# Attention's turned weights and values in float32 instead of float16 halves

## What was changed

The weight tiles and the values are kept in float32. ScalarE copies a turned bank once, and that copy frees the bank; VectorE no longer reads it. VectorE writes the values straight into their float32 tile. The product of values and weights is one float32 matmul where there were three of float16. ScalarE makes the high half of an expert piece and no longer a scaled copy of it, and the low half moves from GpSimd to VectorE, one step later, at the end of VectorE's step. A value projection now takes neither ScalarE nor GpSimd.

```diff
-        v_hi = [sb(f"v_hi{i}", [P, NT, P], F16) for i in range(2)]
-        v_lo = [sb(f"v_lo{i}", [P, NT, P], F16) for i in range(2)]
+        vals = [sb(f"vals{i}", [P, NT, P]) for i in range(2)]
...
-        wt_hi = sb("wt_hi", [P, NT, 512], F16)
-        wt_lo = sb("wt_lo", [P, NT, 512], F16)
+        wt = sb("wt", [P, NT, 512])
...
 # TensorE, turn
-                wait(pe, wt_split, no - 1)
+                wait(pe, wt_copied, no - 1)
...
 # TensorE, values
-                    pe.wait_ge(proj_split, NPB * h + 3 * g + 3)
-                    pe.wait_ge(wt_split, NBK * h + bank_no(4 * q + 4))
+                    pe.wait_ge(proj_read, NPB * h + 3 * g + 3)
+                    pe.wait_ge(wt_copied, NBK * h + bank_no(4 * q + 4))
                 for b in range(4 * quarter, 4 * quarter + 4):
                     o = max(0, b - 4 * g) * P
-                    for p, (vx, wx) in enumerate(((v_hi, wt_hi), (v_hi, wt_lo), (v_lo, wt_hi))):
-                        last = pe.matmul(p_z[:, o:], vx[parity][:, b, :], wx[:, b, o:], start=(b == 0 and p == 0),
-                                         stop=(b == 4 * g + 3 and p == 2))
+                    last = pe.matmul(p_z[:, o:], vals[parity][:, b, :], wt[:, b, o:], start=(b == 0), stop=(b == 4 * g + 3))
...
 # VectorE, read_projection
-                wait(v, proj_split, no - 1)
                 if what == 2:
                     v.scalar_tensor_tensor(
-                        by_cos[k % 2][:, :].rearrange("p (t e) -> p t e", t=4), p_proj[:, :].rearrange("p (t e) -> p t e", t=4),
+                        vals[parity][:, 4 * b:4 * b + 4, :], p_proj[:, :].rearrange("p (t e) -> p t e", t=4),
...
+                wait(v, proj_split, 2 * NB * h + rotated_before(k - 1))
...
-            def low_halves(h, p, which):
...
+            def piece_low(h, i):
+                v.wait_ge(we_hi_done, h * NT + i + 1)
+                v.scalar_tensor_tensor(we[i % 2][:, 1, :], we_in[i % 2][:, :], WS, we[i % 2][:, 0, :], ALU.mult,
+                                       ALU.subtract).then_inc(we_lo_done, 1)
...
 # VectorE, step
-                behind = lagged(h, i, LAG, prev)
-                if behind:
-                    low_halves(behind[0], behind[2], (0, 1))
...
-                if behind:
-                    low_halves(behind[0], behind[2], (2, 3))
...
                     maximum(h, i)
+                if got := lagged(h, i, 1, prev):
+                    piece_low(got[0], got[2])
...
 # ScalarE
-                if what == 2:
-                    act.wait_ge(proj_read, no + 1)
-                    act.activation(v_hi[parity][:, 4 * b:4 * b + 4, :], by_cos[k % 2][:, :].rearrange("p (t e) -> p t e", t=4),
-                                   ACT.Copy).then_inc(proj_hi_done, 1)
...
-                    act.activation(wt_hi[:, b:b + m, i % 4 * P:(i % 4 + 1) * P],
-                                   p_turn[(bank_no(p) + n) % 2][:, 0:m * P].rearrange("p (j n) -> p j n", j=m), ACT.Copy,
-                                   scale=PS).then_inc(wt_hi_done, 1)
+                    act.activation(wt[:, b:b + m, i % 4 * P:(i % 4 + 1) * P],
+                                   p_turn[(bank_no(p) + n) % 2][:, 0:m * P].rearrange("p (j n) -> p j n", j=m),
+                                   ACT.Copy).then_inc(wt_copied, 1)
...
-                act.activation(we[i % 2][:, 0, :], we_in[i % 2][:, :], ACT.Copy, scale=WS)
-                act.activation(we_in[i % 2][:, :], we_in[i % 2][:, :], ACT.Copy, scale=WS).then_inc(we_hi_done, 1)
+                act.activation(we[i % 2][:, 0, :], we_in[i % 2][:, :], ACT.Copy, scale=WS).then_inc(we_hi_done, 1)
...
 # GpSimd: proj_low of a value projection and piece_low are gone
```

More of the change, by code:

```diff
@@ L44 @@
 WS = 64.0
-PS = 256.0
 ZS = 64.0
@@ L76, in chunk_no, with rotated_before @@
     return sum(len(chunks(i)) for i in TILES[:p])
+def rotated_before(k):
+    return 2 * (k // 3) + min(k % 3, 2)
 def bank_no(p):
@@ L357, in attention_phase @@
         wt_turned = sem("wt_turned")
-        wt_hi_done = sem("wt_hi_done")
-        wt_split = sem("wt_split")
+        wt_copied = sem("wt_copied")
         pv_done = sem("pv_done")
@@ L493, in scores @@
                 if i % 4 == 0 and quarter == 0:
-                    pe.wait_ge(proj_split, NPB * h + 3 * (i // 4) + 2)
+                    pe.wait_ge(proj_split, 2 * NB * h + 2 * (i // 4) + 2)
                 c0 = 512 * quarter
@@ L651, in inverses @@
                 v.scalar_tensor_tensor(diag[:, :, :],
-                                       ident[:, :].rearrange("p (a n) -> p a n", a=1).to_broadcast([P, 4, P]), ZS / PS,
+                                       ident[:, :].rearrange("p (a n) -> p a n", a=1).to_broadcast([P, 4, P]), ZS,
                                        inv_total[:, :].rearrange("p (j a) -> p j a", a=1).to_broadcast([P, 4, P]),
                                        ALU.mult, ALU.mult).then_inc(diag_done, 1)
-            def low_halves(h, p, which):
[L657 to L667, removed]
             def read_z(h, g):
@@ L710, in proj_high @@
                 b, what = k // 3, k % 3
-                if what == 2:
-                    act.wait_ge(proj_read, no + 1)
-                    act.activation(v_hi[parity][:, 4 * b:4 * b + 4, :], by_cos[k % 2][:, :].rearrange("p (t e) -> p t e", t=4),
-                                   ACT.Copy).then_inc(proj_hi_done, 1)
-                else:
+                if what < 2:
                     act.wait_ge(turned_done, 2 * NB * h + 2 * b + what + 1)
@@ L737, in exponentials, with copy_turned @@
                                bias=bias[:, i % 4:i % 4 + 1]).then_inc(exp_done, 1)
-            def high_halves(h, p, which):
+            def copy_turned(h, p, which):
                 i = TILES[p]
@@ L777, in step @@
                 if behind:
-                    high_halves(behind[0], behind[2], (0, 1))
+                    copy_turned(behind[0], behind[2], (0, 1))
                 if i < NT:
@@ L785, in step @@
                 if behind:
-                    high_halves(behind[0], behind[2], (2, 3))
+                    copy_turned(behind[0], behind[2], (2, 3))
                 if i < NT:
@@ L815, in proj_low @@
                 b, what = k // 3, k % 3
[L816 to L821, removed]
+                if what < 2:
+                    pool.wait_ge(proj_hi_done, 2 * NB * h + 2 * b + what + 1)
                     pool.wait_ge(turned_done, 2 * NB * h + 2 * b + what + 1)
@@ L841, in z_low @@
                 pool.tensor_tensor(z_half[:, 1, :], z[:, :], z_half[:, 0, :], ALU.subtract).then_inc(z_split, 1)
[L843 to L846, removed]
             for k in range(NPB):
@@ L861, in step @@
                     z_low(got[0], got[2])
-                if i < NT:
-                    piece_low(h, i)
             heads(pool, step)
```

## The computation

```python
scores = where(causal, q @ k.T / sqrt(128), 0)
max_v = max(abs(scores), -1)
sgn = sign(scores)
attn_w = sgn * exp(sgn * scores - max_v)
attn = attn_w / (sum(abs(attn_w), -1) + 1e-06)
z = attn @ v
out = einsum('bqhd,hdm->bqm', z, W_O) + b_O
```

## The kernel as it stood

| what | value |
|---|---|
| time, median of 3 runs | 3239.12 us (3237.14 to 3240.89) |
| profiled execution: its time, its span | 3241.63 us, 3239.7 us |
| TensorE matmul busy, share of the span | 2608.4 us, 81% |
| VectorE busy | 2206.1 us, 68% |
| ScalarE busy | 1825.1 us, 56% |
| GpSimd busy | 1881.0 us, 58% |
| 1500 to 1800 us (inside attention): TensorE, VectorE, ScalarE, GpSimd busy | 245.31, 241.31, 215.36, 207.18 us of 300 |
| granted TensorE clock there, share of full speed | 0.95 |

### Profiler output for the unedited kernel

How to read it: one execution, slowest core, us unless ns; L and a number is a source line. 1 busy time by engine, 2 the same in 40 slices (tenths; PEclk the granted TensorE clock), 3 DMA queues, 4 the chain that set the end, 5 groups by cost and what they waited for, 6 DMA issues and landing times. The chain is left out here.

```text
span 3239.7 us, 61973 instructions
## 1 busy us (share of the span) xinstructions
PE 2608.4 (81%) x19360; PEld 1583.4 (49%) x19360; DVE 2206.1 (68%) x4306; ACT 1825.1 (56%) x3223; POOL 1881.0 (58%) x1944
## 2 busy tenths in 40 slices
PE   3778887787878888888788787876899899999993
PEld 1344444444444444444444444433344567677772
DVE  3467877877778787787787777865577544444552
ACT  0156776767668667577677676775100344444551
POOL 3366766666667666567676666763111466666662
PEclk9888999999999999899999999988899899999997
DMA  7121121221211212212112121111631688888888
GB/s 174 53 59 51 55 66 41 63 66 43 68 54 52 67 40 63 63 44 68 45 60 63 41 66 62 48 58 42 252 112 48 169 208 195 210 187 203 187 186 220
DMA packets 186160, 312.08 MB, mean 96 GB/s; under 512 B 18112, under 2 KB 119360, under 8 KB 178816
## 3 DMA queue, kind: packets, MB, share of 16 engines
q1 hardware_dynamic: 146784, 210.12, 20.6%
q0 software_dynamic: 37632, 91.25, 14.5%
q10 hardware_dynamic: 1440, 7.23, 0.6%
HBM read 357.28 MB, written 122.70 MB: 148 GB/s over the span
## 5 line engine op out<-in xcount | busy, mean ns | idle before, releaser
L836 POOL TENSOR_TENSOR a<-a,sign 128x512 f32<-128x512 f32 (+3 forms) x640 | 641.1, 1027 | 550.2 <-ACT a L736 538.0
L665 DVE SCALAR_TENSOR_TENSOR wt_lo<-p_turn,wt_hi 128x512 f16<-128x512 f32 (+3 forms) x640 | 370.5, 607 | 368.0 <-ACT wt_hi L747 363.7
L747 ACT ACTIVATE wt_hi<-p_turn 128x512 f16<-128x512 f32 (+3 forms) x640 | 328.5, 542 | 471.6 <-PE p_turn L522 469.8
L522 PE MATMUL p_turn<-ident_a,a 128*128 128x128 f32 x2176 | 365.0, 287 | 82.1 <-DVE wt_lo L665 48.2
L522 PEld LDWEIGHTS p_turn<-ident_a,a 128*128 128x128 f32 x2176 | 269.3, 147 | 220.4 <-issue 97.6
L1422 PE MATMUL p_up<-xd_hi,wd 128*128 128x128 f16 x3840 | 344.9, 221 | 37.1 <-issue 16.8
L1392 POOL DMA_INDIRECT scratch_sum<-y,tok_at x160 | 253.8, 1586 | 195.4 <-ACT y L1461 119.8
L479 PE MATMUL p_proj<-x_hi,w_hi 128*128 128x512 f16 x512 | 221.9, 433 | 154.9 <-DVE by_sin L604 107.7
L1422 PE MATMUL p_up<-xd_lo,wd 128*128 128x128 f16 x1920 | 335.8, 221 | 0.0
L639 DVE TENSOR_REDUCE total<-a 128x1 f32<-128x128 f32 (+15 forms) x256 | 326.6, 1276 | 0.3 <-POOL a L836 0.3
L1422 PEld LDWEIGHTS p_up<-xd_hi,wd 128*128 128x128 f16 x3840 | 303.5, 99 | 45.0 <-issue 28.5
(11 more groups left out here) (184 smaller groups left out, 6377.0 us busy)
## 6 DMA issues: line engine op xcount, KB each, us to landing
wd<-scratch_wsplit SPq DMA_DIRECT2D x160, 1280.0 KB
we_in<-in_wexp SPq DMA_DIRECT2D x256, 160.0 KB, 2.4
scratch_wsplit<-we SPq DMA_DIRECT2D x256, 160.0 KB, 2.2
scratch_z<-z_half SPq DMA_DIRECT2D x64, 256.0 KB, 2.0
zs<-scratch_z SPq DMA_DIRECT2D x16, 1024.0 KB, 13.9
w_in<-in_wqkv SPq DMA_DIRECT2D x16, 768.0 KB, 4.2
sum<-scratch_sum SPq DMA_DIRECT2D x8, 1024.0 KB, 8.2
scratch_sum<-in_zero SPq DMA_DIRECT2D x1, 4352.0 KB, 49.5
```

What stands on the lines that cost most here:

```text
L522: last = pe.transpose(p_turn[s][:, j * P:(j + 1) * P], a[i % 4][:, (b + j) * P:(b + j + 1) * P], ident[:, :])
L665: v.scalar_tensor_tensor(wt_lo[:, b:b + m, cols], p_turn[(bank_no(p) + n) % 2][:, 0:m * P].rearrange("p (j n) -> p j n", j=m), PS, wt_hi[: ...
L747: act.activation(wt_hi[:, b:b + m, i % 4 * P:(i % 4 + 1) * P], p_turn[(bank_no(p) + n) % 2][:, 0:m * P].rearrange("p (j n) -> p j n", j=m) ...
L836: pool.tensor_tensor(a[i % 4][:, cols], a[i % 4][:, cols], sign[i % 4][:, cols], ALU.mult).then_inc(signed_done, 1)
```

## Expected

The prediction took attention to be bound by a loop between TensorE and VectorE, neither full. Some 220 us of TensorE's waits gone, less 114 us of float32 work, gives 106 us: 3133 us, range 3055 to 3215.

## On the chip

Change in run time: +2.2%.

The changed kernel takes 3309.72 us (median of four runs, 3308.26 to 3309.93) against 3238.13 us before: 72 us more, a ratio of 1.0215 (95% interval 1.0188 to 1.0242). The forecast was 3133 us.

What follows compares the result with a forecast made beforehand.

Steps and rivals of the forecast that it cites:

- float32 product: TensorE's values of 16 heads: float32 costs 0.21 us more per 512 columns, over 544 widths 114 us, nearly all on the path.
- The step on the waits: TensorE's waits: with VectorE waiting for no turn, about two thirds of 338 us go, some 220 us.
- 338 us of waits: TensorE idle: 146.5 and 59.9 us ahead of projections, 48.2 us ahead of turns, 83.7 us ahead of values.
- The third of them that was to turn into waits for ScalarE's copies: TensorE: the rest of the 338 us, beyond the 220 us, becomes waits for ScalarE's copies, which still wait for turns.
- The 256 low halves of pieces: VectorE's new work: at no more than 607 ns each, at most 155 us.
- The rival named in the forecast: Projection waits pass to ScalarE, only about 60 us go, 114 us of float32 outweigh them: about 3293 us; slower 0.14.

## Review

### Why the forecast was wrong

The forecast took 220 us of TensorE's waits off and put 114 us of float32 product on; 106 us less was to remain, and 72 us more came. The main cause of the slower time: dropping the halves gave 133 us, and the float32 product alone used up 124 us of that; the pieces' low halves on VectorE, which the sum left out, then cost 77 us. Three steps decide it, two of them wrong.

The float32 product was right in mechanism and nearly in size. With the halves already gone and the pieces left as before, float32 in place of three float16 products took the kernel from 3108.18 to 3232.39 us: 124 us, where 114 were forecast. With the pieces' low halves on VectorE the difference was 143 us.

The step on the waits failed: "about two thirds of the 338 us of waits" were to go, 220 us. They did not go: in the view of the whole span the same four waits of TensorE (for the projection's bank, for the row of inverses ahead of the values, and for the turned bank) came to 349 us before, 304 us in the kernel before without the work on the low halves, and 347 us in the changed kernel. The third of them that was to turn into waits for ScalarE's copies came to 10 us, ahead of the turns. The forecast held that VectorE, once it waits for no turn, reaches the projection's bank early. It does not, and its wait moved. It spent 364 us waiting for high halves before the change and 15 us for absolute values; after it, 485 us for absolute values, which ScalarE makes behind copies that themselves wait for TensorE's turns. TensorE's waits ahead of the projections came to 218 us before, 170 us with only the halves gone, and 237 us in the changed kernel. With the first absolute values put ahead of the copies the changed kernel gave back 43 us, so that order holds a part of it; the rest of the moved wait is not explained by a run.

That leaving out the halves still gave 133 us (3241.36 to 3108.18 us) owes more to something that the forecast did not have: of 139 us between the two profiled spans only 53 us are idle time of TensorE, and 86 us are shorter busy time of as many matmuls, at a granted clock of 0.962 instead of 0.934.

The 256 low halves of pieces were sized (at most 155 us; 199 us measured) and then left out of the sum, without a reason given. That step failed on size, and above all on place. They stood at the end of VectorE's step, between the maximum and the read of the projection's bank, behind VectorE's waits and not in them, and they freed the piece's buffer so late that ScalarE waited 42 us for loads. The move of the low halves to VectorE alone, in the kernel before, cost 93 us (3334.12 us); taking it out of the changed kernel gave 77 us; moving the low halves behind the read, with VectorE's busy time unchanged, gave 88 us (3221.27 us). Without them at that place the changed kernel was 0.3 to 0.6% faster than before, and with them it is 2.1% slower.

The three parts add up: 133 us gained; 124 and 58 us paid for float32 and for the pieces, each alone with the halves gone; and 19 us more when both are there (3309.72 less 3108.18 is 201 us). That makes 68 us more, and 72 were measured: the kernel before took 3238.13 us beside the changed kernel and 3241.36 us beside the parts. Of the 178 us between forecast (106 us less) and outcome (72 us more), 87 are the gain that was too large, 77 the pieces and 10 the float32 product; the rest is the difference between those two times.

The rival named in the forecast had the direction: too few waits go, and the float32 work outweighs them. Its waits ahead of the projections were to pass over to ScalarE, though, and they are still ended by VectorE's reads of the bank. That its 3293 us lie near the 3309.72 us is luck: it had 60 us for the gain, where the halves gave 133 us, and nothing for the pieces, which cost 77 us.

### What to carry to other kernels

A wait that a change takes away from one instruction may be taken up by the next one in the same engine's list: before counting it as gained, follow the later operands back, and see whether they hang on the same producer. Work moved to an engine with idle time comes cheap only where it fills that idle time: ahead of the engine's own waits, and not between them and what others wait for. So look at what the engine waits for right after the new place, and at what is read or freed there; here the place of one operation was worth 88 us, with VectorE's busy time unchanged. And price a product's format and the copies that it saves apart, each with a run of its own, since the two nearly cancelled here (133 us gained, 124 us paid).

### What the hardware showed

TensorE's granted clock was a mean of 0.934 in the kernel before, and 0.962 in the run with only the halves gone. With full and half speed (2.4 and 1.2 GHz) as the only two levels, that is an estimated 13% and 7.6% of the span at half, about 428 and 236 us. A float16 product of 512 columns in the projections took 431 ns on average before and 390 ns there. The view of these products in the changed kernel (minimum, median, maximum ns) shows both levels:

```profile
L480 PE MATMUL p_proj<-x_hi,w_hi x492: 379/379/634, 150.1 to 2175.1; 128*128 128x512 f16 x164
```

With 379 ns at full and 634 ns at half speed, an estimated 20% of them ran at half before and 4% there. So the kernel with fewer waits gave TensorE more than the waits: 86 us of its 139 us were shorter busy time for as many matmuls. What part of the 86 us the clock made was not isolated.

The same low half, 128x320 on VectorE, took between 480 and 1457 ns; the view is that of its line in the changed kernel (minimum, median, maximum ns).

```profile
L663 DVE SCALAR_TENSOR_TENSOR we<-we_in,we x256: 480/698/1457, 183.2 to 2296.4; 128x320 f16<-128x320 f32 x128
```

The one of 1.25 us quoted above ran while GpSimd multiplied signs into a tile (from 1007.56 us, 2.03 us long). The Trainium skill, on the page SBUF — State Buffer, section Who interferes with whom, says that a VectorE instruction with two inputs in SBUF contends with a GpSimd instruction that reads SBUF. The trace agrees: 31 of the 256 low halves ran while GpSimd was idle, and they took 480 to 483 ns; the 150 during which it was busy from start to end took 950 ns on average. No run here took GpSimd's work away, and some low halves beside a busy GpSimd took 480 ns too.

The Trainium skill, on the page FP8 and Floating Point Precision, section TensorE Precision Notes, gives a true float32 product four passes through the array. The trace agrees: the estimated 0.855 us for 512 columns is 3.98 times the 0.215 us between the starts of two float16 matmuls, and the 0.86 us from the starts of the changed kernel's float32 matmuls 4.0 times.
